# Moving the first weight transfer, the key clearing, the warm-up products and the GpSimd start of an eight-core decoder layer

**Profile.** The page is one execution under the profiler, slowest core; times in us unless marked ns, Lnnn a source line. Parts: engine busy times, 40 slices in busy tenths (PEclk is TensorE's granted clock), DMA queues, the critical chain, the costliest instruction groups (busy, mean ns, idle before and its releaser), DMA issues.

```text
span 100.2 us, 1761 instructions; the slowest of 8 cores (98.9 to 100.2 us)
## 1 busy us (share of the span) xinstructions
PE 92.7 (93%) x586; PEld 77.8 (78%) x586; DVE 70.8 (71%) x205; ACT 50.4 (50%) x115; POOL 51.5 (51%) x78
## 2 busy tenths in 40 slices
PE   5976999999999889999999999999999996989890
PEld 5966885456899779998999988999898573657550
DVE  6840899929787849489198965845975899888711
ACT  0534559945851664415324715544637746435360
POOL 0391199405996488079979923005326314654400
PEclk9999999999999999999999999999999999999999
DMA  2889999999982000000000000000000000000011
GB/s 48 151 216 294 332 298 307 359 320 308 278 280 114 0 0 7 3 0 3 0 0 7 0 0 0 0 0 0 0 7 3 0 0 0 0 0 7 0 52 52
DMA packets 3305, 8.63 MB, mean 86 GB/s; under 512 B 480, under 2 KB 1632, under 8 KB 3040
## 3 DMA queue, kind: packets, MB, share of 16 engines
q1 hardware_dynamic: 3152, 8.46, 28.0%
q10 hardware_dynamic: 144, 0.05, 0.2%
HBM read 8.25 MB, written 0.26 MB: 85 GB/s over the span
## 4 chain that ended last, share of the span: by engine, by line
PE 76%; DVE 7%; DMA 6%; ACT 3%; issue 2%; POOL 1%; SPq 1%; POOLq 1%; ACTq 0%
PE ps L771 15%; PE ps L939 8%; PE ps L781 7%; PE ps L625 7%; DMA w_in<-in_w_first 6%; PE ps L656 5%; PE ps L745 4%; PE ps L691 4%; PE ps L728 3%; PE ps L673 3%; PE ps L956 3%; PE ps L859 3%; PE ps L879 3%; PE ps L895 3%; PE ps L721 2%
## 5 line engine op out<-in xcount | busy, mean ns | idle before, releaser
L771 PE MATMUL ps<-xnT,w_fc 128*128 128x128 f32 x128 | 14.9, 276 | 0.4 <-ACT xnT L1135 0.4
L771 PEld LDWEIGHTS ps<-xnT,w_fc 128*128 128x128 f32 x128 | 14.6, 192 | 0.5 <-ACT xnT L1135 0.5
L939 PE MATMUL ps<-w_gu,xnT 128*128 128x384 f32 (+1 forms) x32 | 10.0, 465 | 0.6 <-ACT xnT L1068 0.6
L939 PEld LDWEIGHTS ps<-w_gu,xnT 128*128 128x128 f32 x32 | 5.9, 190 | 4.1 <-ACT xnT L1068 1.0
L502 POOL TENSOR_TENSOR wv<-ffn_w,w_inv 128x704 f32<-128x704 f32 x6 | 8.3, 1390 | 1.0 <-DVE w_inv L1549 0.7
L517 POOL TENSOR_TENSOR ffn_w<-wv,w_scale 128x704 f32<-128x704 f32 x6 | 8.2, 1390 | 0.2 <-DVE wv L1555 0.2
L781 PE MATMUL ps<-w_fc,hid 128*128 128x256 f32 x32 | 7.5, 382 | 0.0
L956 PE MATMUL ps<-w_in,steps 128*128 128x256 f32 (+1 forms) x24 | 6.2, 396 | 0.3 <-ACT steps L1195 0.3
L781 PEld LDWEIGHTS ps<-w_fc,hid 128*128 128x128 f32 x32 | 5.8, 190 | 0.7
L656 PE MATMUL ps<-uT,w_in 128*128 128x256 f32 (+1 forms) x24 | 5.1, 354 | 1.3 <-DMA w_in<-in_w_first 1.3
L963 PE MATMUL ps<-ones 128*128 128x128 f32 x28 | 5.2, 372 | 1.1 <-DVE ones L1341 1.1
(11 more groups left out here) (221 smaller groups left out, 231.3 us busy)
## 6 DMA issues: line engine op xcount, KB each, us to landing
ffn_w<-in_ffn_w SPq DMA_DIRECT2D x6, 352.0 KB, 10.8
w_fc<-in_w_fc SPq DMA_DIRECT2D x1, 2048.0 KB, 19.2
w_fc<-in_w_fc SPq DMA_DIRECT2D x1, 1024.0 KB, 21.0
w_in<-in_w_z SPq DMA_DIRECT2D x1, 512.0 KB, 9.5
w_out<-in_w_out SPq DMA_DIRECT2D x1, 512.0 KB, 13.0
w_in<-in_w_rest SPq DMA_DIRECT2D x1, 384.0 KB, 7.5
w_in<-in_w_first SPq DMA_DIRECT2D x1, 264.0 KB, 6.5
x<-in_x SPq DMA_DIRECT2D x2, 128.0 KB, 2.8
```

Source lines behind the costliest of these rows:

```text
L771: last = pe.matmul(to[:, tile(j)], m.w_fc1[:, kk, col:col + P], m.xnT[:, kk, tile(c)], start=(kk == 0), stop=(kk == KD - 1))
L939: last = pe.matmul(to[:, 0:w], m.xT[:, c, k, :], m.w_gu[:, k, at:at + w], start=(k == 0), stop=(k == KD - 1))
```

**Old kernel.**

| what | value |
|---|---|
| time, median of 3 runs | 101.68 us (101.58 to 101.74) |
| profiled execution | 101.9 us, its slowest core's span 100.2 us |
| spans of the eight cores | 98.9 to 100.2 us |
| busy: TensorE, VectorE, ScalarE, GpSimd | 93%, 71%, 50%, 51% of the span |
| chain that ended last | TensorE 76%, VectorE 7%, transfers 6% (all of it `w_first`), ScalarE 3% |
| issue to landing: x, `small`, `w_first`, `w_rest` | 2.8, 2.9, 6.5, 7.5 us |
| size: x (each of 2), `small`, `w_first` | 128, 53.5, 264 KB |

**Reference program.**

```
x: (8, 256, 256) f32, ctx: (8, 256, 256) f32; one sequence (256 x 256) per core
x = x + mixer(layernorm(x))      # mixer: u = layernorm(x); u + mamba(u); then + gated MLP of its rms norm
    zxbcdt = u @ in_proj_w.T     # 1160 outputs: z 512, channels 640, time steps 8
    channels: 4-tap causal convolution, silu; dt = softplus(...); decays; scan over time; out projection
    h1 = rms(x) @ fc1_w.T; (a * silu(g)) @ fc2_w.T
x = x + mlstm(layernorm(x), ctx, ctx)   # 4 heads of 64, keys and values from ctx, decay mask, head norm
x = x + fp4_ffn(layernorm(x))    # weights and activations quantised in blocks of 16, 704 hidden
layernorm(x) = (x - mean) / sqrt(var + 1e-5)
```

**Patch.** SyncE's queue no longer carries `w_first`; ScalarE issues it on its own queue, ahead of `small`. GpSimd clears the whole of `kT` in one memset after the identity matrix, and the transfers into `kT` wait for that. GpSimd's order at the start becomes: identity, `kT`, the two inverse roots, the masks, the gate sum of `small`. The warm-up products go from 14 before the transposes to 9 before and 1 after them.

```
 sync:
-        sp.dma_start(m.w_first, a["w_first"]).then_inc(s["w_first_in"], 16)
...
+        sp.wait_ge(s["no_keys"], 1)
         for par in range(2):
             sp.dma_start(m.kT[lanes, par::2, :], a["ctxT"][lanes]).then_inc(s["kT_in"], 16)
 gpsimd:
+        def clear_keys():
+            pool.memset(m.kT[:], 0.0).then_inc(s["no_keys"], 1)
...
+        identity()
+        clear_keys()
+        layer_rstd(0, 0)
+        layer_rstd(0, 1)
+        masks(0)
+        masks(1)
         kv_gate()
-        masks()
 tensor:
-            pe.wait_ge(s["no_keys"], 1)
             pe.wait_ge(s["kT_in"], 32)
...
-            keep_warm(bank[7], 10)
+            keep_warm(bank[7], 9)
...
         begin()
-        keep_warm(bank[7], 4)
         turn_u(0)
         turn_u(1)
+        keep_warm(bank[7], 1)
         channels(0, 0)
 scalar:
         def begin():
+            act.dma_start(m.w_first, a["w_first"]).then_inc(s["w_first_in"], 16)
             act.dma_start(m.small[:], a["small"]).then_inc(s["small_in"], 16)
             act.wait_ge(s["small_in"], 16)
             act.wait_ge(s["preset"], 1)
             act.activation(m.neg_a[:], m.head_c[:, 1, :], ACT.Exp).then_inc(s["exp_a"], 1)
 vector, presets:
-            for par in range(2):
-                last = dve.memset(m.kT[par * XD:(par + 1) * XD, 1 - par::2, :], 0.0)
-            last.then_inc(s["no_keys"], 1)
```

More of the change, by code:

```diff
@@ L421, in _, with select, identity @@
         chain = Chain(pool, s["pool_chain"])
-        def masks():
+        def select(t, pattern, compare, fill, mult):
+            return pool.affine_select(out=t[:], in_=t[:], pattern=pattern, compare_op=compare, fill=fill, base=0,
+                                      channel_multiplier=mult)
+        def identity():
             pool.memset(m.ident[:], 0.0)
@@ L426, in masks, with clear_keys @@
             pool.wait_ge(s["filled"], 1)
-            def select(t, pattern, compare, fill, mult):
-                return pool.affine_select(out=t[:], in_=t[:], pattern=pattern, compare_op=compare, fill=fill, base=0,
-                                          channel_multiplier=mult)
             select(m.ident, [[-1, P]], ALU.not_equal, 1.0, 1).then_inc(s["consts"], 1)
[L433 to L436, removed]
+        def clear_keys():
+            pool.memset(m.kT[:], 0.0).then_inc(s["no_keys"], 1)
+        def masks(k):
+            if k == 0:
+                pool.wait_ge(s["preset"], 1)
+                select(m.le, [[1, P]], ALU.is_ge, 0.0, -1).then_inc(s["consts"], 1)
+                return
             select(m.gt, [[-1, P]], ALU.is_gt, 0.0, 1)
```

**Outcome.** Slower: a run takes 4.1% more time than it did.

The changed kernel takes 105.92 us, the median of 4 runs (105.22 to 106.54), against 101.71 us (101.58 to 101.83) before. The ratio is 1.041 with a 95% interval of 1.033 to 1.049: slower by 4.2 us. The prediction had the direction right, and its number, 102.1 us in a range of 100.4 to 103.3, was far too low. The profiled execution is the fastest of the four, 105.22 us, against 101.9 us for the profiled one of before.

The account below looks back on a forecast made before the run. The bound was taken as TensorE's first projection: 7.3 + 1.75 = 9.0 us instead of 8.3 on the slowest core, so 101.7 + 0.7 = 102.4, a few tenths less if early; forecast 102.1 us, range 100.4 to 103.3.

Parts of the forecast that it names:

- a moved start moves the end: Whole kernel: span less TensorE's first projection stays 91.9 us (core 5), so the end moves as much as the start.
- the start would come 0.3 to 1.0 us earlier: TensorE's first projection: starts at about 7.3 to 8 us, a gain of 0.3 to 1.0 us taken alone.
- the landing of `w_first` on core 0: Transfer that core 0's first projection awaits: issued about 0.9 us earlier, landing near 7.3 instead of 8.17 us.
- `small` behind `w_first` would hold up ScalarE: ScalarE's queue: small lands at 6.3 to 7.3 us; its exponential and one copy of uT add some 0.9 us.
- a core meets its projections at the half clock: TensorE's projections: products end at 5.1 us, little runs until 7.3; 3.5 us at half clock cost about 1.75 us.
- The rival: TensorE before the projections: transposes and one product keep the clock rising, only the earlier start remains, 100.7 us; faster 0.40.

**Why the prediction gave the right sign and a size far too small.**

The main cause: **the warm-up products were cut from 14 to 9 ahead of the transposes, so that TensorE ran its first projections at half its clock**, for about six microseconds on the slowest core (granted clock 0.50 from 9 to 15 us), which cost 3.2 us of its span in the profiled execution, of the 3.3 us by which that span grew. With the 14 products put back and all else of the change kept, the ratio to the kernel before was 1.005 and the profiled execution took 102.13 us; with only the cut made in the kernel before, six executions took 104.73 to 106.31 us, 105.65 us in the median. The median of the changed kernel is 0.7 us above its profiled execution; for that part there is no trace.

**That a moved start moves the end: right.** The prediction took the span less the moment of the first projection as a constant, 91.9 us. With the 14 products put back it is 91.9 us again on the slowest core (100.2 - 8.29), on another chip and with the changed queues. The half clock changed it, to 95.1 us on the slowest core of the changed kernel.

**That the start would come 0.3 to 1.0 us earlier: wrong.** The step taken was that the first projection starts at 7.3 to 8 us, with x perhaps delayed, and the sum took the early end of that, 7.3 us. Seven of the eight cores started at 7.45 to 8.03 us, but the slowest started at 8.36 us, where the slowest was 8.31 us before. The prediction moved the landing of `w_first` on core 0 only by the 0.9 us of its earlier issue, to 7.3 us. It landed at about 4.4 us there, and at 4.8 us on the slowest core, core 7, and was no longer what TensorE waited for; but it now came in beside x instead of behind it: x took 4.3 us instead of 2.5 us on that core, and the second normed tile came 1.3 us later (7.39 instead of 6.10 us). The chain of waits begins with x instead of `w_first`. What shows that the second transfer did this is the run with `w_first` put back behind x on SyncE's queue and nothing else changed: its transposes started at 5.2 to 6.1 us instead of 6.0 to 7.3 us. The transfer engines' share does not show it; from 3 to 4 us it was 1.09 on core 7 and 1.20 before. The Trainium skill, "DMA: Bandwidth & Descriptors", section "Queues, rings and completion order", says that each transfer engine takes turns between the queues that have work for it; the later x of this trace agrees with that.

**That `small` behind `w_first` would hold up ScalarE: not on the path.** `small` came later, in 5.2 instead of 2.6 us on core 7, and the exponential of it ran at 6.47 us instead of 4.26 us, but ScalarE's next work, the copy of the first transposed tile, could not start before 7.78 us. The 0.9 us that the prediction allowed for it did not arise.

**That a core meets its projections at the half clock: right in kind, and the term that was mis-sized.** The prediction priced it at 3.5 us of half clock on a late core whose clock had not risen, 1.75 us. That price was about right on three cores of the profiled execution, which lost 1.6 us (span less start 93.5 us against 91.9 us). The other five lost 2.9 to 3.2 us, core 7 among them with a stretch of about 6 us. Only two of the eight cores had the clock still down; on the other six it had been up and fell again while TensorE worked, which the prediction had not thought of. In the sum, 0 instead of -1.0 us for the start and +3.2 instead of +1.75 us for the clock give 101.9 + 3.2 = 105.1 us, and the profiled execution took 105.22 us. These are terms measured in that same execution, so the sum accounts for it and is no test. The other three executions took up to 106.54 us. In the two longest of them the slowest cores have spans of 104.8 and 104.6 us and a printed clock of 1.000, like the cores whose clock had not risen; with `w_first` on SyncE's queue such a core lost 4.2 us (104.2 us, started at 8.12 us). That this is the rest of the loss is likely and not shown.

**The rival, that the transposes and the one product behind them keep TensorE busy enough: wrong on the cores that decide.** It did hold on single cores: with `w_first` on SyncE's queue one core began at 6.42 us at the full clock and ended at 98.3 us, 1.9 us below the slowest core of before. But the slowest core then took 104.2 us. In the changed kernel's own executions only two of the 32 spans, both 98.8 us, look like this.

The Trainium skill, "TensorE: Matmul & The Clock Gate", Part 1, states that "the default state is throttled, and activity releases the throttle". The runs agree: the first products of every core have weight loads of 333 ns, later ones 190 ns. They also show the clock lost again, with loads of 333 ns in the stretches at 0.50. Which of the two the projections got went with the number of products ahead of them: in the profiled executions with 14 products no core lost its clock there, whereas with nine ahead of the transposes and one behind all eight cores did in the changed kernel and in the kernel before with only that cut, and five of eight with `w_first` put back on SyncE's queue. It was not the pause alone: with 14 products and `w_first` on SyncE's queue, one core waited 1.81 us ahead of its projections and ran them at the full clock, while with nine, pauses of 0.7 us were followed by the loss.

Two things remain open. Why one core's clock falls at 9 us while another's stays up after the same program was not settled; it differs between cores and executions. And no run tried a number between 9 and 14 ahead of the transposes. Even 14 did not keep the clock on every core every time: in 2 of 19 executions of the kernel before, and in 2 of 10 with only the products put back, one core had the mean clock (0.967 or 0.983) that goes with such a stretch in the traces; these executions have none.

**What to carry to other kernels.**

Products that only warm TensorE are to be sized for the core that comes off worst, not for a typical one. Before cutting them, compare their end with the first real product's start on every core, and read the durations of the weight loads at both clocks: too few of them, with a pause behind them, cost several microseconds here, while the products themselves cost nothing as long as something else is still awaited. And a second queue was no second path: issued beside a transfer that was wanted first, a larger one delayed it.

**What the runs showed of the hardware.**

- The granted clock fell to 0.50 while TensorE was working through its projections without a break, not during the idle time ahead of them (core 7: 1.00 in 5 to 8 us with 0.86 of 3 us busy, 0.50 from 9 us on). The first projections behind a pause can therefore look healthy (0.61 us for four records) and the loss begin a microsecond later.
- On one and the same program the cores lost either 1.6 us or 2.9 to 3.2 us (mean clock 0.983 and 0.967 where the fall was recorded), and nothing between.
- A clock that has not risen since the start is printed as 1.00. Core 4 of the changed kernel has a printed mean of 1.000 and weight loads with a median of 332 ns.
- Two transfers of 128 KB each took 2.5 us beside one of 53.5 KB on the other queue and 4.3 us beside one of 264 KB (core 7 of the two kernels, the medians of the two), issued at the same moments in both.
- Ten records of warm-up products behind the transposes took 2.34 us at the half clock on core 0 and 1.28 us on core 5, which had the full clock by then (nine products ahead of the transposes, five behind).
